# Delta attention in a six-stage decoder: norms and gates of the next group moved into the current group's levels, output projection done chunk by chunk, loop body of eight groups

### What does this kernel compute?

```python
q = short_conv(hidden_states @ Wq, conv_q_w)      # four taps, then silu
k = short_conv(hidden_states @ Wk, conv_k_w)
v = short_conv(hidden_states @ Wv, conv_v_w)
g = -jnp.exp(A_log) * jax.nn.softplus((hidden_states @ Wfa @ Wfb) + dt_bias)
beta = jax.nn.sigmoid(hidden_states @ Wb)
q = l2norm(q) * D ** (-0.5)
k = l2norm(k)
def step(S, inp):                                  # over the tokens, one state per sequence and head
    qt, kt, vt, gt, bt = inp
    S = S * jnp.exp(gt)[..., :, None]
    u = (vt - jnp.einsum('bhk,bhkv->bhv', kt, S)) * bt[..., None]
    S = S + kt[..., None] * u[..., None, :]
    ot = jnp.einsum('bhk,bhkv->bhv', qt, S)
    return (S, ot)
go = hidden_states @ Wga @ Wgb
o = rmsnorm(o, o_norm_w) * jax.nn.sigmoid(go)
x = x + o @ Wo
```

### Which lines change?

The arithmetic is the same. What moves:

- **TensorE's order.** The projections start one place earlier (before the second level's pairs), so that all six stand ahead of level 5; `k_squares` (sums of squares of the keys) goes from the recurrence to behind level 3, `out_gate` to behind level 5, `q_squares` to behind level 6. Nothing but `diagonal` stands between the chunks of the recurrence.
- **ScalarE's order.** The norm of the keys (Ln, Exp) goes from between chunks 2 and 3 of the recurrence to between levels 4 and 5; silu 3, 4, 5 and the tanh stand before the recurrence.
- **GpSimd's order.** `keys` goes to behind the scaling of level 5; the power of the norm is taken chunk by chunk.
- **Output projection.** `project_out`, `factor`, `rms` and `add_out` work on one chunk (two tiles) at a time, from inside `recur`, in PSUM banks 4 and 5 (the projections' banks) instead of 0 to 3.
- **Loop.** A body holds eight steps instead of four, and the loop runs three times instead of seven.

```diff
...
-        NS, NCU, TU, SUB = 2, TJ * 2, 2 * L, 4
+        NS, NCU, TU, SUB = 2, TJ * 2, 2 * L, 8
         wqkv = sb("wqkv", [P, 3, KD, P])
...
         qsq = sb("qsq", [P, TU])
-        gm, kn = nsq, qsq
+        gm = kn = nsq
         W_ = sb("Wr", [P, NS, P])
...
         e2 = sb("e2", [P, 2, NCU])
-        ss = sb("ss", [P, NCU])
-        fac = sb("fac", [P, NCU])
+        ss = sb("ss", [P, TJ, NS])
+        fac = sb("fac", [P, TJ, NS])
         KINDS = [(n, s) for n in (1, 0, 2) for s in range(NS)]
         Q_DONE = 4
-        GT, OG, QS, KS, DG, VT, MISC = 0, 2, 4, 5, 7, 9, 11
+        GT, KS, OG, QS, DG, VT, MISC = 0, 2, 4, 6, 7, 9, 11
...
         def second(ap, w):
...
                             pe.wait_ge(S["p_conv"], J - 1)
+                        if j < 2 and 1 <= u <= nmain:
+                            pe.wait_ge(S["r_yx"], NCU * (u - 1) + 7 + j)
                         t = first_token(u, s)
...
                     def out_gate(u):
                         for s in range(NS):
-                            pe.wait_ge(S["p_max"], NS * u + s + 1)
+                            pe.wait_ge(S["p_ln"], NS * u + s + 1)
                             t = first_token(u, s)
...
                     def k_squares(u):
...
                             pe.wait_ge(S["p_ksq"], NS * u + s + 1)
-                            if s == 0:
-                                pe.wait_ge(S["p_th"], NS * u + NS)
-                            else:
-                                pe.wait_ge(S["p_qc"], u + 1)
+                            pe.wait_ge(S["p_max"], NS * u + s + 1)
                             pe.matmul(misc(u, KS + s), C.ones[:, :], nsq[:, own(s)], start=True, stop=True
...
                     def diagonal(u, s):
-                        pe.wait_ge(S["p_ln"], NS * u + s + 1)
+                        if s == 0:
+                            pe.wait_ge(S["p_th"], NS * u + NS)
+                        else:
+                            pe.wait_ge(S["p_qc"], u + 1)
                         pe.wait_ge(S["p_kn"], NS * u + s + 1)
...
                                 pe.wait_ge(S["p_kq"], NS * (u - 1) + s + 1)
-                                pe.wait_ge(S["r_yx"], NCU * (u - 1) + 5 + s)
                             if l >= 3:
...
                     def y0(u):
...
                             pe.wait_ge(S["l_masked"], 14 * u + s + 1)
-                            if u >= 1:
-                                pe.wait_ge(S["r_yx"], NCU * (u - 1) + 7 + s)
                             for c in range(TJ):
...
                                       ).then_inc(S["r_o"], 1)
-
-                    def project_out(u):
-                        q = u % 2
-                        pe.wait_ge(S["r_og"], NCU * u + NCU)
+                        if c >= 1:
+                            project_out(u, c - 1)
+
+                    def project_out(u, c):
                         pe.wait_ge(S["p_wo"], 16 * (u // 2 + 1))
-                        for n in range(NCU):
-                            if n >= 4:
-                                pe.wait_ge(S["r_yx"], NCU * u + n - 3)
-                            pe.matmul(ps[:, n % 4, :], kS[:, q, tokens(n)], wo[:, :], start=True, stop=True
+                        for s in range(NS):
+                            pe.wait_ge(S["r_og"], NCU * u + NS * c + s + 1)
+                            if c >= 1:
+                                pe.wait_ge(S["r_yx"], NCU * u + NS * (c - 1) + s + 1)
+                            elif u < nprep:
+                                pe.wait_ge(S["p_conv"], 6 * u + 5 + s)
+                            elif u >= 1:
+                                pe.wait_ge(S["r_yx"], NCU * (u - 1) + 7 + s)
+                            pe.matmul(ps[:, 4 + s, :], kS[:, u % 2, tokens(TJ * s + c)], wo[:, :], start=True, stop=True
                                       ).then_inc(S["r_y"], 1)
...
                             y0(u)
+                        if prep:
+                            project(u, 0)
+                        if main:
                             pairs(u, 1, LEVELS[1])
                         if prep:
-                            project(u, 0)
+                            project(u, 1)
                         for l in range(1, LAST + 1):
...
                                 level(u, l, LEVELS[l])
-                            if prep and l < LAST:
-                                project(u, l)
-                        if prep:
-                            out_gate(u)
-                        if main:
-                            recur(u, 0)
+                            if prep and l <= 4:
+                                project(u, l + 1)
+                            if prep and l == 3:
+                                k_squares(u)
+                            if prep and l == 5:
+                                out_gate(u)
                         if prep:
...
                         if main:
+                            recur(u, 0)
                             recur(u, 1)
                         if prep:
-                            k_squares(u)
+                            diagonal(u, 0)
                         if main:
...
                             recur(u, 3)
-                        if prep:
-                            diagonal(u, 0)
-                        if main:
                             turn(u, TJ - 1)
...
                         if main:
-                            project_out(u)
+                            project_out(u, TJ - 1)
                         if prep:
...
                     def k_norm(u):
-                        act.wait_ge(S["p_qs"], u + 1)
                         for s in range(NS):
...
                             cc = TJ * s + c
-                            act.activation(A_[:, u % 2, cc, :], Y_[:, cc, :], ACT.Square, accum_out=ss[:, cc:cc + 1])
-                        if c == TJ - 1:
-                            act.drain().then_inc(S["r_ms"], 1)
+                            act.activation(A_[:, u % 2, cc, :], Y_[:, cc, :], ACT.Square, accum_out=ss[:, c, s:s + 1])
+                        act.drain().then_inc(S["r_ms"], 1)
...
                             silu(u, 0)
-                        for l in range(3, LAST + 1):
-                            if main:
-                                level(u, l, LEVELS[l])
-                            if prep:
-                                silu(u, l - 2)
+                            silu(u, 1)
                         if main:
-                            recur(u, 0)
+                            level(u, 3, LEVELS[3])
                         if prep:
-                            tanh(u)
+                            silu(u, 2)
                         if main:
-                            recur(u, 1)
-                        if prep:
-                            silu(u, 5)
-                        if main:
-                            recur(u, 2)
+                            level(u, 4, LEVELS[4])
                         if prep:
...
                         if main:
-                            recur(u, 3)
+                            level(u, 5, LEVELS[5])
+                        if prep:
+                            silu(u, 3)
+                            silu(u, 4)
+                        if main:
+                            level(u, 6, LEVELS[6])
+                        if prep:
+                            silu(u, 5)
+                            tanh(u)
+                        if main:
+                            for c in range(TJ):
+                                recur(u, c)
                         if prep:
...
                                 op.then_inc(S["r_new"], 1)
-
-                    def factor(u):
-                        dve.wait_ge(S["r_ms"], u + 1)
-                        dve.scalar_tensor_tensor(fac[:, :], ss[:, :], 1.0 / P, e2[:, u % 2, :], ALU.mult, ALU.add)
+                        if c >= 2:
+                            add_out(u, c - 2)
+                        if c >= 1:
+                            factor(u, c - 1)
+
+                    def factor(u, c):
+                        dve.wait_ge(S["r_ms"], TJ * u + c + 1)
+                        dve.scalar_tensor_tensor(fac[:, c, :], ss[:, c, :], 1.0 / P, e2[:, u % 2, c:NCU:TJ],
+                                                 ALU.mult, ALU.add)
                         dve.drain().then_inc(S["r_var"], 1)
...
-                    def add_out(u):
-                        dve.wait_ge(S["r_rs"], u + 1)
-                        for n in range(NCU):
-                            r = NCU * (u % 2) + n
-                            dve.wait_ge(S["r_y"], NCU * u + n + 1)
-                            dve.scalar_tensor_tensor(x[:, r, :], ps[:, n % 4, :], fac[:, n:n + 1], x[:, r, :],
+                    def add_out(u, c):
+                        dve.wait_ge(S["r_rs"], TJ * u + c + 1)
+                        for s in range(NS):
+                            r = NCU * (u % 2) + TJ * s + c
```

(49 more changed lines are left out.)

### Where does the old version spend its time?

One profiled execution on the slowest core, in us unless ns is written; L12 is line 12 of the kernel. 1 busy time (PEld: TensorE's weight loads), 2 busy tenths in 40 slices (PEclk: granted clock), 3 DMA queues, 4 the chain that ended last, 5 costly groups with the idle time before them and its releaser, 6 DMA issues. The chain is left out here.

```text
span 6566.7 us, 101276 instructions
## 1 busy us (share of the span) xinstructions
PE 5487.7 (84%) x37850; PEld 3543.6 (54%) x37850; DVE 2835.7 (43%) x5984; ACT 2261.1 (34%) x5200; POOL 1984.5 (30%) x2881
## 2 busy tenths in 40 slices
PE   5788758886676888888888888888889799979998
PEld 3454444443333666656655665665566455557675
DVE  3354431112232555555555555555555466642112
ACT  3344431112113444444444344343434255531110
POOL 1132110000000554454455445445444443302001
PEclk9888879998787989989999899999999899979999
DMA  3000020000100000000000000000000100005554
GB/s 81 0 0 0 0 78 0 0 0 11 42 4 13 15 15 15 12 10 15 10 15 15 15 12 10 15 10 15 15 15 6 46 5 1 1 18 176 178 171 139
DMA packets 150744, 196.88 MB, mean 30 GB/s; under 512 B 36368, under 2 KB 104720, under 8 KB 150288
## 3 DMA queue, kind: packets, MB, share of 16 engines
q1 hardware_dynamic: 116048, 143.59, 7.0%
q10 hardware_dynamic: 29136, 30.54, 1.4%
q0 software_dynamic: 5120, 16.78, 0.8%
HBM read 154.06 MB, written 36.83 MB: 29 GB/s over the span
## 5 line engine op out<-in xcount | busy, mean ns | idle before, releaser
L1635 POOL TENSOR_TENSOR d_KQ<-d_KQ,d_dec 128x256 f32<-128x256 f32 x896 | 601.2, 692 | 686.5 <-PE ps L1169 640.7
L1099 PE MATMUL ps<-d_xT,d_wqkv 128*128 128x512 f32 x1536 | 747.1, 632 | 0.8 <-DVEq L1483 0.8
L1099 PEld LDWEIGHTS ps<-d_xT,d_wqkv 128*128 128x128 f32 x1536 | 290.0, 199 | 316.4 <-issue 300.9
L1481 DVE SCALAR_TENSOR_TENSOR d_conv<-ps,d_cw,d_conv 128x509 f32<-128x509 f32 (+2 forms) x576 | 431.2, 749 | 66.7 <-issue 37.6
L1169 PE MATMUL ps<-d_KQ,d_kS 128*64 128x64 f32 x6656 | 301.6, 233 | 162.0 <-POOLq L1638 93.2
L1506 DVE TENSOR_TENSOR d_M<-ps,d_maskf 128x256 f32<-128x256 f32 x448 | 189.8, 424 | 535.8 <-PE ps L1169 531.8
L1169 PEld LDWEIGHTS ps<-d_KQ,d_kS 128*64 128x64 f32 x6656 | 267.6, 145 | 208.2 <-POOLq L1638 103.8
L1670 POOL MEMSET d_M<- 128x1024 f32 x1 | 1.0, 951 | 1193.9 <-POOLq L54 1193.9
L2472 PE MATMUL ps<-e_xs,e_w 128*112 128x256 f32 x1472 | 321.5, 379 | 0.0
L1387 ACT ACTIVATE d_Y<-ps,d_rowm 128x256 f32<-128x256 f32 x256 | 119.8, 480 | 577.6 <-PE ps L1191 577.6
L608 PE MATMUL ps<-g_xT,g_w 128*128 128x512 f32 x704 | 307.7, 600 | 4.1 <-PEq L113 4.1
(11 more groups left out here) (426 smaller groups left out, 11252.4 us busy)
## 6 DMA issues: line engine op xcount, KB each, us to landing
e_w<-in_L_ffn_w SPq DMA_DIRECT2D x46, 896.0 KB, 7.8
e_w<-in_L_ffn_w ACTq DMA_DIRECT2D x23, 896.0 KB, 6.8
d_bdec<-scratch SPq DMA_DIRECT2D x32, 512.0 KB, 3.6
e_xr<-rows_in SPq DMA_DIRECT2D x23, 512.0 KB, 3.9
rows_out<-e_rows SPq DMA_DIRECT2D x23, 512.0 KB, 6.3
rows_in<-zero SPq DMA_DIRECT2D x2, 4096.0 KB, 13.8
g_w<-in_L_attn_W SPq DMA_DIRECT2D x2, 2816.0 KB, 19.3
x<-in_x SPq DMA_DIRECT2D x4, 1024.0 KB, 8.8
```

Source lines behind the costliest of these rows:

```text
L1099: mm = pe.matmul(ps[:, 4 + J % 2, :], wqkv[:, n, k, :], xT[:, k, t:t + L], start=(k == 0), stop=(k == KD - 1))
L1481: dve.scalar_tensor_tensor(out[:, 3 - t:L], src[:, 0:L - 3 + t], cw[:, n, bass.ds(head(u), 1), t], out[:, 3 - t:L], ALU.mult, ALU.add)
L1635: pool.tensor_tensor(kq2[:, i], kq2[:, i], D1.broadcast_to((P, nblk, w)), ALU.mult)
```

### How long did it take before?

| | |
|---|---|
| median of 3 runs | 6574.57 us (6570.91 to 6575.32) |
| profiled execution: time / span | 6568.53 us / 6566.7 us |
| PE busy | 5487.7 us (84%) |
| DVE / ACT / POOL busy | 2835.7 (43%) / 2261.1 (34%) / 1984.5 us (30%) |
| steps of the delta stage | 2141 to about 5200 us of the span, 32 steps |
| costliest group of the kernel, L1099 (projections), PE | 747.1 us, 1536 matmuls of 632 ns |

### What did the forecast say?

TensorE was taken to bound the delta stage; its idle time falling 8.0 us over 31 steps (248 us) plus 24 us of loop boundaries gave 272 us, 6575 - 272 = 6303 us; predicted 6305 us, range 6245 to 6400 us.

### Faster or slower?

Faster: a run takes 6.3% less time than it did.

| | before | after |
|---|---|---|
| median | 6574.94 us (6570.91 to 6578.67, 4 runs) | 6161.15 us (6158.02 to 6170.18, 4 runs) |
| ratio, 95% interval | | 0.9373 [0.9357, 0.9389] |
| PE busy / span | 5487.7 / 6566.7 us | 5309.8 / 6156.1 us |

The account below looks back on a forecast made before the run.

Parts of the forecast that it names:

- TensorE bounds the stage and only its idle time can go: Delta stage: TensorE is busy 82.60 us of a 94.20 us step, so a step can shrink only by 11.6 us idle.
- The forecast of 272 us: Whole kernel: 248 us of TensorE's idle time in the delta stage plus 24 us of loop boundaries.
- The waits named: TensorE's waits for ScalarE's copy (138.0 us), GpSimd's scaling (93.2) and the tanh (50.1) go: 281 us, 9.1 a step.
- the small gaps: Delta stage, projection against add and first chunk: removing these gaps brings some more, with no size of its own.
- The new waits: Each step: recurrence's first chunks without filler, queries' sums behind the tanh, projection behind the previous chunk's addition; 1 us each.
- 8.0 us a step: Delta stage: TensorE's idle time falls from 11.6 to some 3.6 us a step, 248 us over 31 steps.
- Four boundaries: Loop: four of the seven boundaries go, at 6.1 us each, 24 us in all.
- The prediction's way to a slower kernel: Recurrence: additions and powers add 3.1 us for each of three chunks, eviction 2 us; about 6620 us; slower, chance 0.04.

### Why the direction was right and the size too small

The main cause: in the delta stage TensorE is the bound, and the change takes away its waits, which cost twice, once as idle time (232.6 us less) and once as slower matmuls behind them (177.4 us less busy time for the same matmuls). Together they are the 410 us by which the stage shrank.

- **TensorE bounds the stage and only its idle time can go: half right.** It is busy for 94% of the stage now (2495 of 2649 us). That no matmul was taken away was true; that therefore no busy time could go was the step that failed. The forecast of 272 us had only idle time in it and put the busy time at nothing, and 177 us of busy time went. The granted clock of the stage rose from 0.91 to 0.97 of full speed (2.4 GHz; the lower level is 1.2 GHz), the projections fell from 632 to 603 ns, the matmuls of the diagonal blocks (keys by queries, done beside the recurrence) from 408 to 275 ns. In the kernel before, eight of these took 1.92 us behind a wait of 4.45 us, at a clock of 0.50, and 1.05 us when the wait was gone. These rows were in the old trace; the prediction read the length of the waits and not the matmuls behind them.
- **That the waits cause it was shown by filling one.** With eleven needless matmuls in the 4.5 us wait of the kernel before, and ScalarE's work as it was, the clock behind it was 1.00, the diagonal's matmuls took 282 ns instead of 408, and all but the fillers together 63 us less. Of the other 114 us of busy time that went, the projections' 39 us went with their wait when they alone were moved; the rest was not tried wait by wait. The Trainium skill, "TensorE: Matmul & The Clock Gate", section "What's actually happening", states that the engine's default is its lower clock and that activity releases the higher one. By that rule, the trace agrees: 2672.7 us of busy time at a granted clock of 0.91, 2495.3 us at 0.97.
- **The waits named went as forecast, the small gaps did not.** The wait for ScalarE's copy behind the keys' norm went from 138.0 us to none, that for GpSimd's scaling from 93.2 to 5.1, that for the tanh from 50.1 to 27.3. The new waits were sized well: 46 us for the additions, 27 for the tanh, 10 for a subtraction in the recurrence, 84 in all against 93 forecast. But the forecast of 8.0 us a step also needs some 60 us from "the remaining small gaps", for which no row was read; all idle time outside these waits and the loop's fell from 62 to 49 us. So the idle time sank by 276 - 84 + 27 (the loop's own waits) + 13 = 233 us (232.6 by the windows), where 272 were forecast. This miss made the forecast gain 39 us too large, the one in the busy time 177 us too small.
- **Moving the projections one place earlier alone** made the old kernel 162 us faster (ratio 0.9752 [0.9735, 0.9768]), 94 us idle and 65 us busy time: more than the 93.2 us of the wait that it takes away.
- **The norm's wait did more than stand in TensorE's way.** Filling it quickened the matmuls but not the kernel (ratio 1.0029 [1.0014, 1.0045]): GpSimd's work on the keys, the power of the output's norm and VectorE's additions followed the late norm one after the other, and TensorE waited 74 us there instead of 12. With the keys' norm ahead of the recurrence and the output projection as in the old kernel, TensorE does not wait for the additions at all. The share of the norm, the sums and the tanh was not run alone; as what the other parts leave, it is 414 - 162 - 42 + 28 = 238 us, if the parts add.
- **A wait of 2.2 us costs too.** With a second Ln and Exp of the norm's size put before the last chunk of the changed kernel's recurrence, TensorE waited 67.5 us more in all and was busy 33 us longer; the profiled span grew by 101 us. With needless matmuls in that wait the other matmuls took 23 us less again, but the fillers (140 us) cost more than the wait.
- **The loop: undersized.** Four boundaries were put at 24 us, their waits; a body of four steps in the changed kernel took 42 us more. Of the 45 us by which the profiled stage grew, the loop's waits are 26 us and TensorE's busy time 21 us.
- **The output projection by chunks cost time.** Put back behind the recurrence, it made the changed kernel 28 us faster (6133.5 against 6161.2 us): the chunks bring 46 us of waits for additions and save only 17.5 us of busy time. The prediction's way to a slower kernel (6620 us) had this in it, with additions and a power at 3.1 us for each of three chunks; the additions' waits came to 1.5 us a step. The powers were cheaper than put there, 0.69 us for two columns against 1.64 for eight.

### What carries over to other kernels?

Where TensorE is the bound, read the matmuls behind each wait as well as the wait: if the same shape is slower there, the wait costs more than its length (here 1.5 times for the wait put back, 1.7 for the projections moved, 1.8 for the whole change). Then look which chain ends next, since a wait that is merely filled can come back behind another engine. Move another engine's long block (here 5 us of Ln, Exp and two table loads) out of a dependent chain to where TensorE has independent work, and test each part of a combined change alone: one of these brought 162 us and one lost 28.

### What did the hardware show unexpectedly?

- Behind a wait of 2.90 us (with 0.36 us of wait and 0.69 us of work just ahead of it) matmuls took 5.13 us for what takes 3.70, at a clock of 0.71, and a returned wait of 2.2 us a step added 33 us of busy time over 31 steps.
- In the changed kernel the granted clock is still 0.61 over 3.9 us of the step read, though TensorE's longest wait just ahead of it was 0.88 us, with sixteen matmuls of two columns (1.95 us) behind that. What of the two brings it down was not tested.
- GpSimd's power of 128x8 took 1642 ns, of 128x2 693 ns.
- A loop boundary costs TensorE about 10 us (42 us for four), of which its own wait shows 6.5.
